# First expert of the third mixture on raw turned x, with column-centred weights and the row scale applied behind the product

### What is the reference?

```python
def _layernorm(x, axis=-1, eps=1e-05):
    m = jnp.mean(x, axis=axis, keepdims=True)
    v = jnp.var(x, axis=axis, keepdims=True)
    return (x - m) / jnp.sqrt(v + eps)

def _L3_ffn_ref(x, gate_w, gate_b, w1, b1, w2, b2):
    logits = x @ gate_w + gate_b
    top_vals, top_idx = jax.lax.top_k(logits, TOP_K)
    top_probs = jax.nn.softmax(top_vals, axis=-1)
    onehot = jax.nn.one_hot(top_idx, N_EXPERTS, dtype=x.dtype)
    weights = jnp.einsum('btk,btke->bte', top_probs, onehot)
    h = jnp.einsum('btd,edh->ebth', x, w1) + b1[:, None, None, :]
    h = jax.nn.gelu(h, approximate=False)
    y = jnp.einsum('ebth,ehd->ebtd', h, w2) + b2[:, None, None, :]
    out = jnp.einsum('bte,ebtd->btd', weights, y)
    return out
...
x = x + _L3_ffn_ref(_layernorm(x, axis=-1), ...)
```

### What does the change do?

The first expert's first weights are multiplied with a centring matrix during the linear attention (TensorE into bank 3, copy by ScalarE). x is turned as it is, without its mean taken off, and the first expert's four up products use it and the centred weights, with the turns of the centred x and of the reciprocal deviations put between them. ScalarE copies the row of reciprocal deviations to SBUF, VectorE multiplies the products with it in two halves of 256 columns, and the Gelus of a half wait for that half. The fillers go from 7 to 3 in the linear attention and from 7 to 2 ahead of the mixture. The other seven experts and the router take the normalised x as before.

```diff
+        first_weights, first_scaled = late[:, 2 * INNER:3 * INNER], late[:, 0:INNER]
...
-        TURN = {0: 1, 1: 2, 2: 3, 3: 4, 4: 5, 6: 6, 7: 7}
+        TURN = {0: 1, 1: 2, 2: 3, 3: 4, 4: 5, 6: 6, 5: 7, 7: 8}
...
# ScalarE
             def experts(m):
+                if m == 2:
+                    act.wait_ge(xnT_ps, TURN[5])
+                    copy(xnT[:, 5], bank[3][:, 0:T]).then_inc(xnT_ready, 1)
                 if m:
                     norm_turned([1, 3, 7][m])
+                if m == 2:
+                    act.wait_ge(xnT_ready, TURN[7])
+                    copy(qscaled[:], bank[RSTD_BANKS[7]][:, 0:T]).then_inc(rstd_row_ready, 1)
...
                     src = up_at(m, e)
+                    if m == 2 and e == 0:
+                        src = first_scaled
+                        act.wait_ge(first_scaled_ready, 1)
...
                         for c in range(CHUNKS[m]):
+                            if m == 2 and e == 0 and c == BLOCKS // 2:
+                                act.wait_ge(first_scaled_ready, 2)
                             last = nc.scalar.activation(hs[:, e % RING, 128 * c:128 * (c + 1)], src[:, 128 * c:128 * (c + 1)],
                                                         ACT.Gelu, bias=expert(m, e)[:, bias_at + c:bias_at + c + 1])
...
# ScalarE, linear attention
                 norm_turned(6)
+                act.wait_ge(final_weights, 3)
+                copy(first_weights, bank[3][:]).then_inc(final_weights, 1)
                 act.wait_ge(lno_ps, 2)
...
# VectorE, layer_norm
+                    if n == 7:
+                        dve.wait_ge(up_ps, UP_BEFORE[2] + 1)
+                        dve.wait_ge(rstd_row_ready, 3)
+                        for c in HALVES:
+                            halved = lambda a: a[:, c].rearrange("p (j n) -> p j n", j=BLOCKS // 2)
+                            nc.vector.tensor_tensor(halved(first_scaled), halved(bank[0]),
+                                                    qscaled[:].unsqueeze(1).broadcast_to([D, BLOCKS // 2, T]),
+                                                    ALU.mult).then_inc(first_scaled_ready, 1)
                     return
...
# TensorE, experts
-                turn_norm(n)
-                if m:
-                    if m == 1:
-                        pe.wait_ge(ctx_copied, 2)
+                if m == 2:
+                    pe.wait_ge(x_ready, 7)
+                    nc.tensor.transpose(bank[3][:, 0:T], x[:], ident).then_inc(xnT_ps, 1)
+                    pe.wait_ge(final_weights, 4)
+                    pe.wait_ge(xnT_ready, TURN[5])
+                    for c in range(BLOCKS):
+                        last = mm(bank[0][:, 128 * c:128 * (c + 1)], first_weights[:, 128 * c:128 * (c + 1)], xnT[:, 5],
+                                  start=True, stop=True)
+                        if c == 0:
+                            turn_norm(n)
+                        if c == 1:
+                            scale_row(n)
+                    last.then_inc(up_ps, 1)
+                else:
+                    turn_norm(n)
+                if m == 1:
+                    pe.wait_ge(ctx_copied, 2)
                     scale_row(n)
                     keep_clock(1)
...
-                    if t < E:
+                    if t < E and not (m == 2 and t == 0):
                         up(t)
...
# TensorE, linear attention
+                pe.wait_ge(moe_loaded[2][0], 16)
+                pe.wait_ge(x_ready, 6)
+                mm(bank[3][:], centring[:], expert(2, 0)[:, 0:512], start=True, stop=True).then_inc(final_weights, 1)
                 pe.wait_ge(lno_ready, 1)
...
-                keep_clock(7)
+                keep_clock(3)
...
             linear_attention()
-            keep_clock(7)
+            keep_clock(2)
             experts(2)
```

More of the change, by code:

```diff
@@ L273, in build @@
         centred_ready, late_ready = sem("centred_ready"), sem("late_ready")
+        first_scaled_ready = sem("first_scaled_ready")
         wgt_ready, wT_ps, wT_ready, bias_ps = [sem(n) for n in ("wgt_ready", "wT_ps", "wT_ready", "bias_ps")]
```

### What does the profiler show before the change?

The page is one execution under the profiler, slowest core; times in us unless marked ns, Lnnn a source line. Parts: engine busy times, 40 slices in busy tenths (PEclk is TensorE's granted clock), DMA queues, the critical chain, the costliest instruction groups (busy, mean ns, idle before and its releaser), DMA issues. The chain is left out here.

```text
span 117.3 us, 2770 instructions; the slowest of 8 cores (116.3 to 117.3 us)
## 1 busy us (share of the span) xinstructions
PE 108.3 (92%) x1034; PEld 95.3 (81%) x1034; DVE 69.4 (59%) x242; ACT 63.6 (54%) x186; POOL 30.7 (26%) x62
## 2 busy tenths in 40 slices
PE   6999997999999999995999998989999799999991
PEld 6988985999987788784799984666879587999991
DVE  2257376533666788764459984897675764421151
ACT  4023823576437799895048348673641552674740
POOL 5148926288003000200690005401062021000000
DMA  3789999999999999710000000000000000000000
GB/s 44 148 206 231 233 264 318 375 324 308 363 351 330 310 331 331 281 76 3 3 0 6 3 0 0 0 6 0 0 0 6 0 0 0 3 0 6 0 0 22
DMA packets 4047, 14.30 MB, mean 122 GB/s; under 512 B 577, under 2 KB 1730, under 8 KB 3394
## 3 DMA queue, kind: packets, MB, share of 16 engines
q1 hardware_dynamic: 4034, 14.13, 39.2%
HBM read 14.06 MB, written 0.07 MB: 120 GB/s over the span
## 5 line engine op out<-in xcount | busy, mean ns | idle before, releaser
L1573 PE MATMUL bank<-xnT,moe 128*128 128x128 f32 x160 | 21.8, 278 | 0.5 <-DVE xnT L803 0.5
L1573 PEld LDWEIGHTS bank<-xnT,moe 128*128 128x128 f32 x160 | 19.5, 192 | 0.9 <-DVE xnT L803 0.9
L678 ACT ACTIVATE hs<-bank,moe 128x128 f32<-128x128 f32 x48 | 13.9, 367 | 8.2 <-PE bank L1573 8.2
L1485 PE MATMUL bank<-ones 128*128 128x128 f32 x104 | 17.3, 311 | 1.1 <-POOL ones L409 1.1
L1485 PEld LDWEIGHTS bank<-ones 128*128 128x128 f32 x104 | 15.8, 226 | 1.5 <-POOL ones L409 1.1
L1592 PE MATMUL bank<-moe,hs 128*128 128x128 f32 x120 | 16.6, 278 | 0.0
L1592 PEld LDWEIGHTS bank<-moe,hs 128*128 128x128 f32 x120 | 14.8, 192 | 0.4
L402 POOL TENSOR_TENSOR rstd<-mv,neghalf 128x1 f32<-128x1 f32 x7 | 4.0, 576 | 35.2 <-DVE mv L784 35.2
L1036 DVE SCALAR_TENSOR_TENSOR acc<-bank,wgt,acc 128x128 f32<-128x128 f32 x16 | 5.6, 349 | 10.2 <-PE bank L1592 10.1
L531 ACT ACTIVATE early<-bank 128x384 f32<-128x384 f32 (+2 forms) x11 | 5.4, 491 | 6.0 <-PE bank L1749 2.2
L1499 PE MATMUL bank<-early 128*128 128x128 f32 x48 | 6.6, 281 | 0.0
(11 more groups left out here) (339 smaller groups left out, 220.5 us busy)
## 6 DMA issues: line engine op xcount, KB each, us to landing
moe<-moe_in SPq DMA_DIRECT2D x4, 1028.0 KB, 17.4
moe<-moe_in SPq DMA_DIRECT2D x4, 768.0 KB, 17.5
moe<-moe_in SPq DMA_DIRECT2D x4, 514.0 KB, 12.1
params<-params_in SPq DMA_DIRECT2D x1, 1100.0 KB, 12.4
params<-params_in SPq DMA_DIRECT2D x1, 802.0 KB, 7.7
params<-params_in SPq DMA_DIRECT2D x1, 768.0 KB, 10.4
params<-params_in SPq DMA_DIRECT2D x1, 455.0 KB, 5.1
early<-gens_in SPq DMA_DIRECT2D x1, 384.0 KB, 4.5
```

Source lines behind the costliest of these rows:

```text
L678: last = nc.scalar.activation(hs[:, e % RING, 128 * c:128 * (c + 1)], src[:, 128 * c:128 * (c + 1)], ACT.Gelu, bias=expert(m, e)[:, bias_a ...
L1485: mm(bank[ps][:, 0:128], ones[:], ones[:], start=True, stop=True)
L1573: last = mm(dst, expert(m, e)[:, cols], xnT[:, n], start=True, stop=True)
```

### What were the times without the change?

| | before |
|---|---|
| time, median of 3 runs (lowest to highest) | 119.57 us (119.41 to 119.92) |
| profiled execution, its own time | 119.34 us |
| its span, first to last instruction, slowest core | 117.3 us |
| granted TensorE clock, all cores | 0.999 to 1.000 |
| PE, DVE, ACT, POOL busy | 92%, 59%, 54%, 26% |
| x of the last mixture ready | 97.36 us |
| first up product of the last mixture | 99.41 us |
| last product | 114.92 us |

### What was predicted before the run?

The prediction took TensorE to bound the last mixture. A gain of 1.0 us less about 0.15 gave 0.85 us, of 119.57, so 118.7 us, range 118.3 to 119.4.

### Faster or slower?

Change in run time: -0.6%.

The changed kernel took 118.75 us, the kernel before beside it 119.41 us (medians of 20 runs each); the ratio is 0.994 with a 95% interval of 0.9921 to 0.996, so 0.4 to 0.8% faster. One of the 20 executions of the changed kernel took 128.87 us with four cores at a mean granted clock of 0.85 to 0.86 and is left out of the ratio. In a second comparison the changed kernel took 118.53 against 119.28 us, ratio 0.9941 (0.9921 to 0.9961).

What follows compares the result with a forecast made beforehand.

Steps and rivals of the forecast that it cites:

- The group that leaves the run: First expert's four up products leave TensorE's run in the last mixture: first group 1.16 us, steady group 0.89, counted as 1.0.
- The normalised input: Start of the last mixture's run: one product ahead of the turned centred x and one ahead of the scale row, 0 to 0.15 us late.
- The first expert's Gelus: Last mixture: wait for scale row copy (0.3 us) and scaling, start near 100.2 us, end near 101.35 as TensorE reaches down products.
- The gate weights: Last mixture: router's scores wait for VectorE's second half, gate weights come as late as before, 0 to 0.2 us lost.
- The centring product: Linear attention: about 1.03 us of TensorE and a 0.6 us ScalarE copy, where fillers ran; nothing reaches the path.
- The sum: Whole kernel: 1.0 less about 0.15 is 0.85 us, of 119.57, so 118.7 us.
- The other way: Around the turned x: TensorE idles some 0.4 us, clock falls early in the mixture, 120.6 us; chance of slower 0.07.

### Why the prediction held, and where its terms were off

118.7 us was predicted (118.3 to 119.4) from 119.57 before, and 118.75 us was measured beside 119.41 (ratio 0.994). The main cause is that TensorE's run of the last mixture, in which one product follows another from the first one on, lost the four up products of the first expert. In the kernel before with only these four products moved ahead of the run (on an input that is ready earlier, so at no cost) the last multiply-add started 16.69 us after x was ready instead of 17.58, 0.89 us less; in the changed kernel it was 16.96. The account closes: 17.58 less 0.89, plus 0.13 for the order in the head (the stretch from x ready to the router's products), plus 0.14 for the late Gelu of the first expert, is 16.96.

- **The group that leaves the run, put at 1.0 us between 1.16 and 0.89: mis-sized.** It is worth 0.89, the price of a group behind running work. The first group took longer because it stood behind a wait; the router's products stand there now and take 0.39 us where they took 0.29.
- **The normalised input, put at 0 to 0.15 us late because one product lies ahead of each turn: right.** The turn of the centred x waited behind a product, and the normalised input came 0.13 us later. With both turns put ahead of those products it came at 1.70 us after x again, and 0.13 us was won at the end (time ratio to the kernel before 0.9917).
- **The first expert's Gelus, foreseen from 2.8 to 4.0 us after x and done just as TensorE comes to the first down product: later, and without a term of their own in the sum.** They ran from 2.99 to 4.27 us. The two steps ahead of them (copy of the scale row, scaling) followed as described, but 0.13 us later through the head, and the four Gelus took 1.28 us and not 1.14: on the scaled products in SBUF one took 0.385 us, on products in PSUM 0.364 (medians). TensorE was ready for the down products at 4.29 us, not at 4.0. With the scaling left out 0.14 us was won: 0.03 us of later start, and 0.11 us because a group behind a wait takes 1.16 us instead of 1.06.
- **The gate weights, put at 0 to 0.2 us lost: nothing.** They came about as late as before, as foreseen (ready 5.40 us after x against 5.52), but TensorE does not ask for them then: it turned them at 6.84 us before and at 6.21 now, so they were 0.8 us early.
- **The centring product is hidden: right.** With it and the filler cut but the old mixture the time was 119.38 against 119.28 us (ratio 0.9998 to 1.0021) and the distance from x on was unchanged.
- **The sum.** The losses, put at 0.15 us, were 0.27, and the gain was put 0.11 too high, so the sum said 0.85 where the profiles give 0.62 and the times 0.66 to 0.75. The two errors have the same sign. That the time still fell within 0.05 us of 118.7 is luck: the kernel before ran at 119.41 us beside it and not at 119.57, the median of three runs.
- **The other way, a lower clock for the cut fillers: right as a danger, wrong in place.** It was feared for the idle time around the turned x. TensorE idled 0.46 us there and the clock stayed at 1.00. (The price named, 120.6 us, should have been 118.7 plus 1.16 and 0.89, or 120.75, and the 1.16 us group is the one that has left the run.) The fillers cut alone, with no centring product, took 120.14 us (ratio 1.0065): TensorE idled 1.43 us in one piece in the linear attention, where it idled 0.53 before, and ran at clock 0.50 for about 3 us behind it on five cores. In the changed kernel the 1.02 us centring product fills that very hole and leaves 0.57 us. The prediction treated the product as a cost that hides; it is also what allows the cut.

### What carries over to other kernels?

In a run that one engine fills without a hole, work taken out is worth the price that it has behind running work (0.89 us here, not 1.16). If the change makes a later group of the run wait, that costs more than the wait: 0.14 us here, where the group started only 0.03 us later. In a chain of short steps at the start, the step that others wait for goes first: products put ahead of a turn delayed everything behind it by 0.13 us. Fillers that hold the clock were replaced here by useful work in the same place at no measured cost; cut without a replacement they cost 0.65% of the time. The low clock did not show in the hole that caused it but in the work some 2 us behind it, so that is where to look for it.

### What did the runs show of the hardware?

- With the fillers in the linear attention cut and nothing in their place, TensorE idled 1.42 to 1.43 us in one piece on every core (before: 0.53 to 0.54) and was busy 0.57 to 0.82 of the 2 us around it. On five of eight cores the granted clock fell to 0.50 some 1.5 to 2 us after the hole and stayed there for about 3 us; on three cores it held, with the same instructions and the same hole. In the four executions of that kernel two to five cores lost it, and the slowest core was one of these every time.
- In one execution of the changed kernel the four cores of one die ran at a granted clock of 0.81 from about 34 to 38 us and from 67 to 72 us (two of them on to 41 and 73 us), in parts that are the same in both kernels, and were back at 1.00 in between, with TensorE busy 6.00 of the 6 us from 60 us on. In all 20 executions of that comparison cores of this die had a lower mean clock; in the four of the second comparison none had.
- A group of eight float32 instructions in the mixture took 1.06 us behind running work, its first weight load 0.11 us ahead of its first product, and 1.16 us behind a wait, where load and product began together.
